# LayerNorm sums moved between engines in a two-layer convolution network of 16 images

## The chip, the cores and the metric

The kernel runs on one core of one Trainium2 chip. The metric is device time in microseconds (us) of one execution. The kernel before takes 2510.18 us (median of 3 runs, 2499.67 to 2511.11). TensorE (PE in the profile) multiplies, VectorE (DVE), ScalarE (ACT) and GpSimd (POOL) do elementwise work, SyncE (SP) issues most transfers. Each engine runs its own instruction list strictly in order and is held to the others by semaphores.

## The reference, cut to what matters

```python
def _gn(v, G=32, eps=1e-5):      # GroupNorm: mean and variance over 24 channels and 32x32 pixels
    ...
def block(x, W1, b1, g1, beta1, W2, b2, g2, beta2, W3, b3):       # layer 0, channels last
    h = einsum('bhwc,oc->bhwo', transpose(x, (0, 2, 3, 1)), W1) + b1
    h = gelu(layernorm(h, g1, beta1), approximate=False)          # LayerNorm over the 768 channels
    h = einsum('bhwc,oc->bhwo', h, W2) + b2
    h = gelu(layernorm(h, g2, beta2), approximate=False)
    h = einsum('bhwc,oc->bhwo', h, W3) + b3
    return transpose(h, (0, 3, 1, 2))
def se(x, W, b):                                                  # layer 1: squeeze and excite
    z = einsum('bc,oc->bo', x.mean(axis=(2, 3)), W) + b
    return x * clip(z / 6 + 0.5, 0, 1)[:, :, None, None]
x = x + block(_gn(x), ...)       # x: (16, 768, 32, 32) float32
x = x + se(_gn(x), W, b)
```

Every tensor is float32. The LayerNorm of an image needs, for each of its 1024 pixels ("tokens"), the variance over 768 channels. The mean is taken out of the weights and the bias beforehand, so that only the sum of squares over the channels is needed.

## The kernel before, in words

Channels lie on the 128 partitions, six blocks of them (`T` = 6), tokens along the free axis in two tiles of 512 (`TILES`, `TOK`). A block of three channel blocks by 512 tokens is one "quarter" of an image (`block(g, i)`, 128x1536 elements).

The images go in eight pairs. A pair is six **jobs** n (role r = n mod 6): layer W1 of the first image (r0) and of the second (r1), W2 of both (r2, r3), W3 of both (r4, r5). Jobs r0 to r3 are "fast": 7 products of quarters in the manner of Strassen, one per **step** k = 1 to 7. Jobs r4 and r5 are plain and have 8 steps. So a pair has 44 steps. In a step TensorE does 27 matmuls of 128x512 (L640, L642, L643): three channel blocks c ("planes" 0 to 2), three outputs, and three products of high and low halves of the numbers, since every operand is split into a high part, which ScalarE makes (`high`, L710), and the rest, which VectorE makes (`low`, L985). `low(n, j)` is the operand of step j+1 of a fast job.

Around this, for each fast job: ScalarE copies products out of PSUM (`copy_out`, L687); VectorE adds the later ones on top (`add(n, 0..2)`, L1020), which frees PSUM banks for steps 4, 7 and the next job's step 1; VectorE forms sums of input quarters (`t_sum`, L1011); then comes the LayerNorm:

- ScalarE squares a quarter (`square(n, 0..3)`, L700) into the one buffer `sq`, in the order of quarters 0, 3, 1, 2.
- GpSimd adds the three planes of `sq` into `sqsum[tile]` (`add`, L939): two instructions of 128x512 for squares 0 and 1, three for squares 2 and 3.
- TensorE sums over the channels (`ln_sum`, L552): four fp32 matmuls with 128 columns of `sqsum` as weights and a column of ones as moving data, so that 512 sums come out as 128x4. It stands in the next job, before plane 1 of steps 2 (tile 0) and 3 (tile 1); `small_at` has the places.
- VectorE scales it (`ln_var`, L1025), GpSimd raises it to the power -0.5 (`ln_rstd`, L948).
- SP stores the 512 values to HBM (L428), waits, and loads them back to all 128 partitions (`bc`, L433): `spread_rstd`, in SP's list at steps 3 and 4 of the next job.
- VectorE multiplies (`normalise(n, 0..3)`, L1031), ScalarE applies gelu (L717) for the job after.

SP's list holds also the weight chunks (`load_chunk`, L408, one of 1152 KB per step, four steps ahead of its use), image loads (`load_x`, L372, four of 768 KB), extra planes for statistics (`load_stats`, L390), residuals, and rows of the second layer's weight `LW` (`load_lw`, L458). Waits of one item hold up all later ones.

Squeeze and excite of an image: VectorE makes its GroupNorm statistics (`gn_...`), `squeeze_input` (L1114) makes 768 means, `spread_means` stores them (L437) and loads them to all partitions (`m_all`, L442), six `squeeze` instructions (L1123) multiply them with the rows of `LW`, `gate` (L1130 to L1139) makes the gains, `excite` (ScalarE, L732) applies them and issues the output transfers. For the first image of a pair this lies in r5 (steps 4 to 8), for the second one in the next pair's r0 (steps 3 to 7) and its r1 (excite).

The order on every engine is written out by hand, step by step, in `job_fast` and `job_plain` of ScalarE and VectorE, in the loop over jobs of SP and GpSimd, and in `small_at` for TensorE. In pair 0 the weights W1, W2 and W3 are also transposed, split and stored (`W2_...`, `W3_JOB`).

Of the kernel before, what the change touches and what calls it, by code (L numbers as in the profile page):

```python
# [149 lines left out]
W3_JOB = 2  # L150
STAGES = 4
# [4 lines left out]
XS_LOAD = {(4, 8): (0,), (5, 1): (1,), (5, 3): (2,), (5, 4): (3,), (5, 6): (4,), (5, 7): (5,)}  # L156


def program(nc, x, W1, b1, g1, beta1, W2, b2, g2, beta2, W3, b3, LW, Lb, out):
# [9 lines left out]
    with ctx:  # L169
# [93 lines left out]
        lw_loaded = [sem(f"lw_loaded{r}") for r in range(T)]  # L263
        r_stored = [sem(f"r_stored{i}") for i in range(TILES)]
# [5 lines left out]
        pool_step = sem("pool_step")  # L270
# [27 lines left out]
        sum_made = sem("sum_made")  # L298
# [64 lines left out]
        def _(sp):  # L363
# [61 lines left out]
            def spread_rstd(n, tile):  # L425
                count = fasts(n)
                sp.wait_ge(rstd_ready, 2 * count + tile + 1)
                sp.dma_start(r_dram[tile].rearrange("(p b) -> p b", p=P), lnr[:, tile, :]).then_inc(r_stored[tile], 16)  # L428
                sp.wait_ge(r_stored[tile], 16 * (count + 1))
                wait(sp, norm_ready, 4 * count)  # L430
                if role(n) == 0 and n > 0:
                    sp.wait_ge(z_ready, 6 * image_of(n))
                sp.dma_start(bc[:, tile, :], r_dram[tile].partition_broadcast(P)).then_inc(bc_loaded[tile], 16)  # L433

            def spread_means(im):
                sp.wait_ge(xse_ready, im + 1)
                sp.dma_start(m_dram.rearrange("(p t) -> p t", p=P), se[:, 0, :]).then_inc(m_stored, 16)  # L437
                sp.wait_ge(m_stored, 16 * (im + 1))
                if im == 0:
                    wait_pieces(sp, N_W2 + N_W3 - 1)  # L440
                wait(sp, z_ready, T * im)
                sp.dma_start(m_all[:], m_dram.partition_broadcast(P)).then_inc(m_loaded, 16)  # L442
# [1032 lines left out]
```

## Time and profile before

| | |
|---|---|
| three runs | 2499.67, 2510.18, 2511.11 us |
| the profiled execution | 2511.47 us, its span 2509.7 us |
| TensorE, busy share | 94% (10260 matmuls) |
| VectorE | 70% |
| ScalarE | 53% |
| GpSimd | 29% |
| mean granted clock of TensorE | 0.972 |

Matmuls are pipelined: their durations overlap, and the time from one start to the next is what counts. A row of the timeline gives start, duration, engine, line, operation, output<-inputs, form and count, and in brackets how long the engine sat idle before it and what ended that. PEclk is the clock that was granted to TensorE: 1.00 is 2.4 GHz, 0.50 is 1.2 GHz, and a mean between them a mixture.

### The profile page before, as it was taken

Reading aid. Unit: us, or ns where it says so; the run is one execution under the profiler, and the core shown is the slowest. Engines: PE = TensorE matmul, PEld = TensorE weight load, DVE = VectorE, ACT = ScalarE, POOL = GpSimd, SP = SyncE. Lnnn points to the kernel's source line nnn. Section 1 sums busy time; section 2 is a strip of 40 time slices with the busy share of each in tenths; the row PEclk is TensorE's granted clock in tenths of the full one; section 3 lists DMA queues with packets and bytes.
Section 4 is the critical chain, followed back from the end, with each engine's and each line's share of the span. In section 5 each row is a group of like instructions: output and inputs, shape, how many; then the busy total and the mean of one; then the engine's idle time right before and its main releaser. Section 6 shows DMA issues by size and latency. Waiting matters only on the chain.

```text
span 2509.7 us, 27066 instructions
## 1 busy us (share of the span) xinstructions
PE 2360.9 (94%) x10260; PEld 1957.6 (78%) x10260; DVE 1752.9 (70%) x1952; ACT 1340.8 (53%) x1416; POOL 738.2 (29%) x427
## 2 busy tenths in 40 slices
PE   5889998999989999899999999899998999989995
PEld 4777886888878888688877888788886888868884
DVE  7777686766857667674867757776686766867655
ACT  4666435663467625575347643575535664357621
POOL 1333203441034400354004530154202532034410
PEclk9999999999989999999999999999999999999997
DMA  6678557675676737757386673766648675576723
GB/s 250 242 284 284 210 189 262 208 248 170 231 281 190 256 128 288 251 187 245 120 317 243 214 240 131 297 228 223 240 142 303 204 240 189 198 295 204 261 72 119
DMA packets 165872, 557.45 MB, mean 222 GB/s; under 512 B 23280, under 2 KB 31728, under 8 KB 132464
## 3 DMA queue, kind: packets, MB, share of 16 engines
q1 hardware_dynamic: 140592, 508.52, 57.9%
q10 hardware_dynamic: 25152, 47.21, 5.3%
q8 instruction: 82, 1.34, 0.2%
q14 instruction: 46, 0.38, 0.0%
HBM read 483.94 MB, written 71.74 MB: 221 GB/s over the span
## 4 chain that ended last, share of the span: by engine, by line
PE 44%; DMA 20%; DVE 12%; POOL 8%; ACT 7%; issue 5%; SPq 2%; ACTq 0%; POOLq 0%; DVEq 0%
PE products L640 14%; PE products L643 14%; PE products L642 14%; POOL sqsum L939 7%; DMA r_dram<-scal 5%; DMA m_dram<-scal 4%; DMA out<-grp 4%; DMA bc<-r_dram 3%; PE small L552 2%; DVE grp L1020 2%; DVE grp L1031 2%; ACT sq L700 2%; ACT grp L732 2%; DMA sq<-in_L_conv_W 2%; DVE a_lo L985 2%
## 5 line engine op out<-in xcount | busy, mean ns | idle before, releaser
L640 PE MATMUL products<-a_hi,wr 128*128 128x512 f32 x3168 | 1264.6, 399 | 80.9 <-DVE grp L1020 68.4
L643 PE MATMUL products<-a_lo,wr 128*128 128x512 f32 x3168 | 1248.1, 394 | 0.0
L642 PE MATMUL products<-a_hi,wr 128*128 128x512 f32 x3168 | 1247.2, 394 | 0.0
L985 DVE TENSOR_TENSOR a_lo<-grp,a_hi 128x1536 fp32r<-128x1536 f32 x288 | 541.9, 1882 | 350.8 <-ACT a_hi L710 349.0
L640 PEld LDWEIGHTS products<-a_hi,wr 128*128 128x128 f32 x3168 | 605.6, 191 | 215.3 <-issue 83.6
L710 ACT ACTIVATE a_hi<-grp 128x1536 fp32r<-128x1536 f32 x288 | 427.6, 1487 | 593.0 <-PE products L643 458.9
L643 PEld LDWEIGHTS products<-a_lo,wr 128*128 128x128 f32 x3168 | 603.0, 190 | 129.7
L642 PEld LDWEIGHTS products<-a_hi,wr 128*128 128x128 f32 x3168 | 605.1, 191 | 122.4
L939 POOL TENSOR_TENSOR sqsum<-sqsum,sq 128x512 f32<-128x512 f32 x256 | 477.8, 1866 | 162.9 <-ACT sq L700 147.9
L717 ACT ACTIVATE grp<-grp,vec 128x512 f32<-128x512 f32 x384 | 284.1, 806 | 185.5 <-DVE grp L1031 185.5
L1031 DVE TENSOR_TENSOR grp<-grp,bc 128x1536 f32<-128x1536 f32 x128 | 226.1, 1776 | 139.3 <-DMA bc<-r_dram 139.2
L939 POOL TENSOR_TENSOR sqsum<-sq 128x512 f32<-128x512 f32 x64 | 132.3, 2067 | 641.2 <-ACT sq L700 641.2
L700 ACT ACTIVATE sq<-grp 128x1536 f32<-128x1536 f32 x128 | 190.3, 1487 | 217.2 <-DVE grp L1020 186.3
L1011 DVE TENSOR_TENSOR grp<-grp 128x1536 f32<-128x1536 f32 x128 | 262.8, 2053 | 8.9 <-ACT grp L717 6.4
L687 ACT ACTIVATE grp<-products,vec 128x512 f32<-128x512 f32 x384 | 233.9, 679 | 8.7 <-PE products L643 8.7
L952 POOL TENSOR_TENSOR scal<-scal 128x1 f32<-128x1 f32 x16 | 8.7, 547 | 696.6 <-DVE scal L1104 696.6
L1020 DVE TENSOR_TENSOR grp<-products,grp 128x1536 f32<-128x1536 f32 x96 | 168.0, 1751 | 23.0 <-PE products L643 22.3
L1045 DVE SCALAR_TENSOR_TENSOR grp<-products,vec,grp 128x512 f32<-128x512 f32 x192 | 131.9, 741 | 42.6 <-PE products L643 42.6
L948 POOL TENSOR_TENSOR scal<-scal 128x4 f32<-128x4 f32 x64 | 109.5, 1711 | 137.5 <-DVE scal L1025 127.6
L552 PEld LDWEIGHTS small<-ones,sqsum 128*128 128x128 f32 x512 | 124.3, 325 | 13.7 <-issue 11.8
L732 ACT ACTIVATE grp<-grp,scal 128x1024 f32<-128x1024 f32 x90 | 105.1, 1231 | 52.3 <-DVE scal L1139 42.9
L725 ACT ACTIVATE grp<-grp,scal 128x1536 f32<-128x1536 f32 x61 | 99.4, 1668 | 46.5 <-DVE scal L1108 46.5
(99 smaller groups left out, 762.1 us busy)
## 6 DMA issues: line engine op xcount, KB each, us to landing
wr<-w_dram SPq DMA_DIRECT2D x249, 1152.0 KB, 6.9
grp<-in_x SPq DMA_DIRECT2D x64, 768.0 KB, 9.0
grp<-in_x SPq DMA_DIRECT2D x32, 1536.0 KB, 11.5
out<-grp ACTq DMA_DIRECT2D x60, 768.0 KB, 6.6
xs<-in_x SPq DMA_DIRECT2D x42, 512.0 KB, 6.2
bc<-r_dram SPq DMA_DIRECT2D x64, 256.0 KB, 5.0
xs<-in_L_conv_W SPq DMA_DIRECT2D x35, 384.0 KB, 9.7
sq<-in_L_conv_W SPq DMA_DIRECT2D x32, 384.0 KB, 4.2
```

What stands on the lines that cost most here:

```text
L640: nc.tensor.matmul(acc, hi, a_hi[:, a, c, :], start=(fresh and c == 0), stop=False, skip_group_check=True)
L642: nc.tensor.matmul(acc, lo, a_hi[:, a, c, :], start=False, stop=False, skip_group_check=True)
L643: mm = nc.tensor.matmul(acc, hi, a_lo[:, a, c, :], start=False, stop=(c == HALF - 1), skip_group_check=True)
L687: nc.scalar.activation(dst[:, o, :], products[:, HALF * banks(n, k) + o, :], ACT.Identity, bias=bias[layer][:, c:c + 1], scale=1.0).then_i ...
L700: nc.scalar.activation(sq[:], block(target(n), i), ACT.Square).then_inc(sq_ready, 1)
L710: nc.scalar.activation(a_hi[:, m % OPS], operand(n, j), ACT.Copy).then_inc(hi_ready, 1)
L717: g = nc.scalar.activation(t[:, o, :], t[:, o, :], ACT.Gelu, bias=bet[layer][:, c:c + 1], scale=gam[layer][:, c:c + 1])
L939: nc.gpsimd.tensor_tensor(total, a, b, ALU.add).then_inc(pool_step, 1)
L985: nc.vector.tensor_tensor(a_lo[:, m % OPS], operand(n, j), a_hi[:, m % OPS].bitcast(F32), ALU.subtract) \
L1011: nc.vector.tensor_tensor(*args, ALU.subtract).then_inc(t_made, 1)
L1020: nc.vector.tensor_tensor(t, products[:, HALF * g:HALF * (g + 1), :], t, ALU.add).then_inc(add_ready, 1)
L1031: nc.vector.tensor_tensor(t, t, bc[:, tile, :].unsqueeze(1).to_broadcast([P, HALF, TOK]), ALU.mult) \
```

## The change

Four edits, made together:

1. The additions of squares go from GpSimd to VectorE (`square_sum`), with the same ten instructions per fast job; each waits by semaphore for the one before.
2. `ln_sum` becomes one fp32 matmul with a column of ones as weights and `sqsum` (128x512) as moving data. The 512 sums come out on one partition. It now stands at plane 0 of steps 2 and 3. `ln_var` scales them there (1x512), and a new transfer turns them into 128x4 for the power.
3. The small transfers (the new one, the store and the broadcast of rstd, and both of `spread_means`) are issued by GpSimd, which waits for each and takes the two tiles one after the other.
4. Squeeze and excite move: in r5 one to two steps earlier, for the second image partly later, into r1 (`squeeze` 5, `gate`) and r2 (`excite`). `load_x` of a pair's second image moves from step 2 of r0 to step 8 of the r5 before, behind that step's weight chunk; the loads of statistics planes and the preparation of W3 move by a step or two.

```diff
 def small_at(n):
     if n > 0 and fast(n - 1):
-        found += [(2, 1, ("ln0", n - 1)), (3, 1, ("ln1", n - 1))]
+        found += [(2, 0, ("ln0", n - 1)), (3, 0, ("ln1", n - 1))]
     if r == 5:
+        found += [(2, 0, ("yg1", 2 * q)), (2, 2, ("yg2", 2 * q))]
         if q + 1 < PAIRS:
-            found += [(2, 1, ("gx1", 2 * q + 2)), (3, 1, ("gx2", 2 * q + 2))]
-        found += [(2, 1, ("yg1", 2 * q)), (3, 1, ("yg2", 2 * q))]
+            found += [(2, 1, ("gx1", 2 * q + 2)), (3, 0, ("gx2", 2 * q + 2))]
+W3_MAKE = {0: 0, 1: 1, 2: 2, 3: 4, 4: 6, 5: 8, 6: 10, 7: 12}
-XS_LOAD = {(4, 8): (0,), (5, 1): (1,), (5, 3): (2,), (5, 4): (3,), (5, 6): (4,), (5, 7): (5,)}
+XS_LOAD = {(4, 8): (0,), (5, 1): (1,), (5, 4): (2,), (5, 5): (3,), (5, 7): (4, 5)}
 # SP
-                    if n > 1 and fast(n - 1) and k in (3, 4):
-                        spread_rstd(n - 1, k - 3)
-                    if (r, k) == (0, 2) and q > 0:
-                        load_x(2 * q + 1)
+                    if (r, k) == (5, 8) and nxt:
+                        load_x(2 * q + 3)
                     if r == 5:
-                        if k == 4:
-                            spread_means(2 * q)
-                        if k == 6:
+                        if k == 5:
                             load_lw(2 * q, 4, 6)
                     if r == 0 and q > 0:
-                        if k == 4:
-                            spread_means(2 * q - 1)
 # TensorE
             def ln_sum(n, tile):
                 claim("small", ln_read, 2 * fasts(n) + tile + 1)
-                pe.wait_ge(sum_made, 2 * fasts(n) + tile + 1)
-                for b in range(BLK):
-                    mm = nc.tensor.matmul(small[:, b:b + 1], sqsum[:, tile, b:TOK:BLK], ones[:, 0:1], ...)
-                mm.then_inc(ln_made, 1)
+                pe.wait_ge(sq_used, 4 * fasts(n) + tile + 3)
+                nc.tensor.matmul(small[0:1, :], ones[:, 0:1], sqsum[:, tile, :], ...).then_inc(ln_made, 1)
 # ScalarE, fast jobs: excite(2q - 1, 0) from r0 step 7 to r1 step 3, excite(2q - 1, 1) from r1 to r2 step 2;
 # plain job r5: excite(2q, 0) and (2q, 1) from steps 7, 8 to 6, 7
 # GpSimd
             def ln_rstd(n, tile):
-                pool.wait_ge(ln_read, 2 * fasts(n) + tile + 1)
-                wait(pool, r_stored[tile], 16 * fasts(n))
+                count = fasts(n)
+                pool.wait_ge(ln_read, 2 * count + tile + 1)
+                pool.dma_start(lnv[:, tile, :], bc[0:1, tile, :]).then_inc(v_turned[tile], 16)
+                pool.wait_ge(v_turned[tile], 16 * (count + 1))
                 nc.gpsimd.tensor_tensor(lnr[:, tile, :], lnv[:, tile, :], mhalf, ALU.pow).then_inc(rstd_ready, 1)
+                pool.wait_ge(rstd_ready, 2 * count + tile + 1)
+                wait(pool, norm_ready, 4 * count)
+                pool.dma_start(r_dram[tile]..., lnr[:, tile, :]).then_inc(r_stored[tile], 16)
+                pool.wait_ge(r_stored[tile], 16 * (count + 1))
+                if role(n) == 0 and n > 0:
+                    pool.wait_ge(z_ready, 6 * image_of(n))
+                pool.dma_start(bc[:, tile, :], r_dram[tile].partition_broadcast(P)).then_inc(bc_loaded[tile], 16)
 # VectorE
+            def square_sum(n, no):
+                tile = (0, 1, 0, 1)[no]
+                total, first = sqsum[:, tile, :], no < 2
+                dve.wait_ge(sq_ready, 4 * fasts(n) + no + 1)
+                ...
+                terms = [(sq[:, 0, :], sq[:, 1, :]), (total, sq[:, 2, :])] if first else \
+                    [(total, sq[:, o, :]) for o in range(HALF)]
+                for s, (a, b) in enumerate(terms):
+                    wait(dve, sq_step, ...)
+                    op = nc.vector.tensor_tensor(total, a, b, ALU.add)
+                    ...
             def ln_var(n, tile):
-                nc.vector.tensor_scalar(lnv[:, tile, :], small[:, 0:BLK], 1.0 / C, EPS_LN, ...)
+                nc.vector.tensor_scalar(bc[0:1, tile, :], small[0:1, :], 1.0 / C, EPS_LN, ...)
 # job_fast(n), VectorE, after the change ("late": the job before was fast; r0's squeeze is that of the image before)
+  k1: t_sum 2, square_sum(n-1, 2), low 2, [r1: squeeze 5]
+  k2: t_sum 3, ln_var(n-1, 0), square_sum(n-1, 3), low 3, [r1: gate]
+  k3: add 0, ln_var(n-1, 1), low 4, t_sum 4
+  k4: normalise(n-1, 0), low 5, square_sum(n, 0)
+  k5: low 6, normalise(n-1, 1), normalise(n-1, 2), [r0: squeeze 0 to 2]
+  k6: add 1, normalise(n-1, 3), low(n+1, 0), [r0: squeeze 3]
+  k7: square_sum(n, 1), add 2, low(n+1, 1), t_sum(n+1, 1), [r0: squeeze 4]
```

The last lines sum up the order in place of its diff. Before, normalise 1 stood in step 4, r0's squeeze 4 and 5 in step 6, and its gate in step 7; nothing of `square_sum` was there. In r5 (VectorE) the six squeezes go from steps 6 and 7 to steps 4, 5 and 6, and `squeeze_input` from step 4 to 3.

## Rows read from the trace of the kernel before

**Rows 1.** Windows, one per job of pair 5; columns PE, PEld, DVE, ACT, POOL busy, PEclk, DMA, GB/s
```profile
1574.72:1621.11 46.39, 37.87 (x172) 31.15 (x170) 29.00 (x45) 20.54 (x21) 5.17 (x4) 0.95 0.87 322
1621.11:1678.72 57.61, 57.16 (x232) 47.21 (x233) 45.03 (x35) 41.13 (x42) 28.30 (x14) 0.92 0.71 241
1678.72:1727.58 48.86, 48.51 (x207) 40.18 (x205) 36.41 (x23) 34.99 (x40) 26.12 (x13) 0.97 0.56 180
...
sum 302.74, PE 292.74 PEld 243.07 DVE 211.68 ACT 164.14 POOL 91.89; mean PE 48.79 PEld 40.51 DVE 35.28 ACT 27.36 POOL 15.31
```

**Rows 2.** Timeline of TensorE in job 30 (r0 of pair 5)
```profile
1574.72 0.39 PE L640 MATMUL products<-a_hi,wr 128*128 128x512 f32 x1
...
1576.76 0.39 PE L640 MATMUL products<-a_hi,wr 128*128 128x512 f32 x1
...
1621.11 0.77 PE L640 MATMUL products<-a_hi,wr 128*128 128x512 f32 x1 [8.52 <-DVE grp L1020]
```

**Rows 3.** Timeline of TensorE at two channel sums, jobs 33 and 31
```profile
1735.74 1.80 PE L552 MATMUL small<-ones,sqsum 128*128 128x1 f32 x8
1737.40 0.47 PE L640 MATMUL products<-a_hi,wr 128*128 128x512 f32 x1
...
1638.79 2.00 PE L552 MATMUL small<-ones,sqsum 128*128 128x1 f32 x8 [0.46 <-POOLq L943]
```

**Rows 4.** Waits of TensorE: engine, line, waited for, total us, times, longest
```profile
PE products L640 <- DVE grp L1020: 68.4, 18, 9.4
```

**Rows 5.** Chain that ended last: start, us, what
```profile
387.21 15.47 DMA m_dram<-scal
...
1575.70 14.83 DMA out<-grp
...
1596.99 15.15 DMA m_dram<-scal
...
2200.37 15.73 DMA m_dram<-scal
```

**Rows 6.** The one wide fp32 matmul, at the end: its timeline row and window
```profile
2486.09 2.93 PE L669 MATMUL products<-m_all,ones 128*128 128x512 f32 x4 [2.21 <-DVE m_all L1437]
...
2486.10:2489.00 2.90, 2.90 (x4) 1.16 (x4) 0.00 (x0) 0.00 (x0) 0.00 (x0) 0.50 0.00 0
```

**Rows 7.** Timeline of VectorE in job 30
```profile
1592.37 0.28 DVE L1114 TENSOR_SCALAR scal<-scal 128x6 f32<-128x6 f32 x1
...
1616.57 0.96 DVE L1123 SCALAR_TENSOR_TENSOR xs<-xs,m_all 128x768 f32<-128x768 f32 x1 [9.79 <-DMA m_all<-m_dram]
```

**Rows 8.** Timeline of SP's transfers in job 29 (r5 of the pair before)
```profile
1544.98 0.33 SPq L437 DMA_DIRECT2D m_dram<-scal  x1
1548.11 0.33 SPq L442 DMA_DIRECT2D m_all<-m_dram  x1
```

**Rows 9.** Landing times of the rstd store (L428), then of its broadcast (L433)
```profile
DMA to landing us min/median/max: 1.4/5.2/10.4
...
DMA to landing us min/median/max: 3.0/5.0/6.8
```

**Rows 10.** Lines by form: busy us, mean ns of one, idle before
```profile
L985 DVE TENSOR_TENSOR a_lo<-grp,a_hi 128x1536 fp32r<-128x1536 f32 x288 | 541.9, 1882 | 350.8 <-ACT a_hi L710 349.0
L1011 DVE TENSOR_TENSOR grp<-grp 128x1536 f32<-128x1536 f32 x128 | 262.8, 2053 | 8.9 <-ACT grp L717 6.4 <-ACT grp L725 1.2 <-DVE grp L1011 0.5
L948 POOL TENSOR_TENSOR scal<-scal 128x4 f32<-128x4 f32 x64 | 109.5, 1711 | 137.5 <-DVE scal L1025 127.6 <-POOL sqsum L939 9.8
L1200 DVE TENSOR_TENSOR xs<-grp,xs 128x384 fp32r<-128x384 f32 x16 | 8.6, 574 | 1.3 <-ACT xs L777 1.3
```

**Rows 11.** Timeline of VectorE, job 32: two `t_sum`, the first beside GpSimd's adds
```profile
1681.71 2.33 DVE L1011 TENSOR_TENSOR grp<-grp 128x1536 f32<-128x1536 f32 x1 [0.44 <-ACT grp L717]
...
1688.10 1.75 DVE L1011 TENSOR_TENSOR grp<-grp 128x1536 f32<-128x1536 f32 x1
```

**Rows 12.** Timeline of GpSimd: the power of one tile beside a `t_sum`
```profile
1697.70 2.46 POOL L948 TENSOR_TENSOR scal<-scal 128x4 f32<-128x4 f32 x1 [1.21 <-DVE scal L1025]
```

More of the change, by code:

```diff
@@ L578, in turn_half @@
                 pe.wait_ge(raw_loaded, 16 * loaded)
-                claim("small" if no % 2 else "turn", half_used, no + 1)
+                claim(half_bank(no), half_used, no + 1)
                 for o in range(HALF):
@@ L588, in turns @@
                         turn_half(no, W2_RAW, 2, no // 4 + HALF * (no // 2 % 2), no % 2)
-                elif n == W3_JOB and c == 2 and k <= 6:
-                    for no in (2 * k - 2, 2 * k - 1):
+                elif n == W3_JOB and c == (1 if k == 1 else 2):
+                    for no in range(W3_MAKE[k - 1], W3_MAKE[k]):
                         turn_half(12 + no, W3_RAW, 3, no // 2, no % 2)
@@ L817, in job_fast @@
                         square(n, 0)
+                        if r == 1 and q > 0:
+                            excite(2 * q - 1, 0)
                     if k == 4:
@@ L926, in _ @@
                                     pattern=[[PPG, P // PPG], [0, PPG]], channel_multiplier=-1).then_inc(const_ready, 2)
-            def add(n, no):
-                tile = (0, 1, 0, 1)[no]
-                total, first = sqsum[:, tile, :], no < 2
-                pool.wait_ge(sq_ready, 4 * fasts(n) + no + 1)
-                if first:
-                    wait(pool, ln_made, 2 * fasts(n) + tile - 1)
-                terms = [(sq[:, 0, :], sq[:, 1, :]), (total, sq[:, 2, :])] if first else \
-                    [(total, sq[:, o, :]) for o in range(HALF)]
-                for s, (a, b) in enumerate(terms):
-                    wait(pool, pool_step, 10 * fasts(n) + (0, 2, 4, 7)[no] + s)
-                    nc.gpsimd.tensor_tensor(total, a, b, ALU.add).then_inc(pool_step, 1)
-                pool.wait_ge(pool_step, 10 * fasts(n) + (2, 4, 7, 10)[no])
-                pool.nop(nofuse=True).then_inc(sq_used, 1)
-                if not first:
-                    pool.nop(nofuse=True).then_inc(sum_made, 1)
@@ L1262, in job_fast @@
                         t_sum(n, 2)
+                        if late:
+                            square_sum(n - 1, 2)
                         if r == 0:
@@ L1267, in job_fast @@
                         low(n, 2)
+                        if r == 1 and q > 0:
+                            squeeze(prev, 5, 6)
                     if k == 2:
@@ L1290, in job_fast @@
                         low(n, 5)
-                        if late:
-                            normalise(n - 1, 1)
+                        square_sum(n, 0)
                     if k == 5:
@@ L1358, in job_plain @@
                             normalise(n - 1, k - 4)
-                    if k == 4 and r == 5 and nxt:
-                        x_stats(q, 2)
+                        else:
+                            squeeze(im, 2 * (k - 4), 2 * (k - 3))
                     if k == 6:
```

147 lines of the change are left out of this document (75 added, 72 removed).

## The prediction, on record before the changed kernel ran

> **What bounds the kernel now.** I read the windows by job first (their sum is one pair), then TensorE's waits, then TensorE's timeline at the two kinds of places where it loses time.
>
> One pair of images takes 302.74 us [rows 1]. A step is 27 matmuls; nine of them start within 1576.76 - 1574.72 = 2.04 us, so they are 0.2267 us apart [rows 2], a step is 6.12 us, and 44 steps are 269.3 us. TensorE is the bound, and 33.4 us per pair are lost to it:
> - eight channel sums. One holds the products up for 1737.40 - 1735.74 = 1.66 us [rows 3]; with the slower first matmuls behind it I take 1.75, so 14.0 us.
> - one wait of 8.5 us before step 7 of r0, for `add(n, 1)` [rows 2]. All waits for `add` make 68.4 us in 18 [rows 4]; the chain of waits passes the late store behind this one in seven pairs, first at 387 and last at 2200 us [rows 5], so 7 x 8.5 = 60 of it.
> - half clock: r1 has a mean granted clock of 0.92 and r2 of 0.97 [rows 1], so 0.08 x 57.61 + 0.03 x 48.86 = 6.1 us of work lost. It falls to 1.2 GHz behind the 8.5 us wait, and at sums that came late, as the one of 1638.79, which had waited 0.46 us for GpSimd's additions [rows 3].
> - the rest, 4.8 us, are the small GroupNorm sums and short waits.
>
> VectorE has work for 211.7 of 302.7 us, but it is in order and waits much: in r2 it is busy 36.4 of 48.9 us [rows 1].
>
> **The change part by part.** All terms go against the profiled execution, 2511.5 us (span 2509.7); the median of the runs, 2510.2, is 1.3 us less, nothing beside the bounds below.
>
> *The channel sum.* The trace has one wide fp32 matmul: 768 columns in 2.93 us at a granted clock of 0.50 [rows 6]; 512 columns at full clock are 2.93 x 512/768/2 = 0.98 us. With the same 0.09 behind it I take 1.07 in place of 1.75: 0.68 x 64 sums = 44, of which I count 42, since two or three sums lie in waits. Bounds: 0.78 (two passes of 0.39, the duration of a single product matmul in [rows 2]), which is 18 more; and 1.75 if weight loads are exposed, which is no gain.
>
> *Squeeze of the second image.* VectorE stands 9.79 us before the first `squeeze`, for the broadcast means [rows 7]. `squeeze_input` was done at 1592.65 [rows 7]. But SP waited for a store of the images (1575.70 + 14.83) until 1590.53, then issued four image loads and weights, and the store of the means, issued at 1596.99 behind them on the same queue, took 15.15 us [rows 5]. In r5, with an idle queue, it took 1548.11 - 1544.98 = 3.13 us [rows 8]. On GpSimd's queue I expect 1592.7 + 1 + 3.1 + 1 + 5.0 (the median of the rstd broadcast, the nearest row of a full broadcast [rows 9]) = 1602.8, before VectorE gets there (1616.57 - 9.79 = 1606.8). Three squeezes of 0.88 follow, so `add(n, 1)` starts at 1609.4 and not 1619.2; TensorE would want it done by 1612.4 and gets it at 1611.2. The next in line after that is `add(n, 2)`, with 1.4 us to spare. So the 8.5 us go, and the half clock behind them, which I take as 2.7 of the 4.6 us in r1: 7 x 11.2 = 78. If the queue gives no relief, 0.
>
> *Additions on VectorE.* 320 instructions of 128x512. From 574 ns for 384 elements [rows 10] and 1.75 us for 1536 alone [rows 11], one is 0.574 + 128 x 1.02 ns = 0.70 us: 224 us. `ln_var` grows from 4 to 512 elements, 0.5 x 64 = 32. Back comes what GpSimd's additions take from VectorE: `t_sum` takes 2.33 us beside them and 1.75 alone [rows 11]; against 1.75 the means of [rows 10] hold 288 x 0.13 + 128 x 0.30 = 76 us. Net 180 us, 5.6 per fast job. The Trainium skill, "SBUF — State Buffer", section "Who interferes with whom", states that a VectorE instruction with two SBUF inputs and a GpSimd one that reads SBUF shut each other out of a shared port; the trace agrees (2.33 against 1.75). Without that relief the net would be 256 us.
>
> What lies on the path? In r2 VectorE would be busy some 42 of 47.5 us. I followed its list by hand, with t from the start of step 1, step 2 at 6.1, step 3 at 13.3, step 7 at 38.7, next job at 44.8. `low 6` can't end before 31.5 (ScalarE's `copy_out` after step 4, then `high`). From there: `normalise` 1 and 2, `add 1` (36.6, wanted at 38.7), `normalise` 3, `low`, `square_sum` 1, `add 2` (43.1, wanted at 44.8), `low`, `t_sum` 1 and 2, `square_sum` 2: 50.7, and TensorE's sum for tile 0 wants it at 44.8 + 6.1 = 50.9. So it closes with 0.2 us to spare where nothing else is in the list, and r1 with `squeeze` 5 and r0's late end misses it by some 0.4. I take 0.5 us for each of 28 jobs: +14. Bounds: 0, and 2.8 (half of the added 5.6) or +78. Half of the half clock at late sums goes, since the additions no longer wait behind another engine's: (6.1 - 2.7)/2 x 7 = 12; I count 13 with pair 0.
>
> *The rstd chain on GpSimd.* `ln_var` of tile 0 ends at t = 8. One tile then holds GpSimd for T = turn + power + store + issues, and the broadcast lands z later. Tile 1 waits for tile 0, so its broadcast lands at 8 + 2T + z. VectorE's `normalise` 2 can wait until about 35 before `add 1` makes step 7 late. Of T, the power is 1.71 us [rows 10]; a store of 2 KB takes 1.4 to 10.4, median 5.2 [rows 9], but mostly with weights ahead of it on SP's queue; the store of means on an idle queue took 3.13 [rows 8]. The turn and an issue by GpSimd have no row; I bound each turn by the store's 1.4 and 5.2. With 3.1 for both and 0.7 for issues T = 8.6, and with z = 5.0 tile 1 lands at 30.2: hidden by 5 us. So 0. With 5.2 twice T = 12.8 and it lands at 38.6.
> The Trainium skill, "DMA: Bandwidth & Descriptors", section "Anatomy of one DMA — SWDGE (gpsimd) path", gives a transfer issued by GpSimd about 2 us fixed; T would be an estimated 6.4, also hidden. No row here shows a transfer that GpSimd issued.
>
> *SP's list.* `load_x` now stands in r5's step 8, where it waits for the stores of the first image. `excite` stands one step of 6.1 us earlier in the list; I take 4.5, so the store of 1575.70 that landed at 1590.5 [rows 5] would land near 1586. Then 3.1 MB of image and the weights of r0's step 5 must pass: 4.2 MB at 322 GB/s [rows 1] is 13.2 us, 1586 + 1 + 13.2 = 1600.2, and step 5 starts at about 1599.3. In r0 of before these weights were ahead of the image. I take 1.2 us in seven pairs: +8 (bounds 0 and 6 us, +42). Without SP's own waits for rstd the other weights come no later. W3's preparation over eight steps, ScalarE's `excite` in r1 and r2 and the moved GroupNorm sums I cost at nothing: ScalarE has 14 us free in r2 and r1's transfers have a step to land; if that cover is gone, `copy_out` 1 makes step 5 of r2 late by up to 4 us, +28.
>
> Sum: 2511.5 - 42 - 78 - 13 + 14 + 8 = 2400.5. Forecast **2400 us**; its own range, with the first two unknowns at moderate values, is 2365 to 2435.
>
> **The rivals.**
> - *Everything hides.* No added wait appears, and all late sums are on time: without +14, +8 and with the other 12 of half clock and some 10 of short waits gone: 2356. For it: GpSimd's contention is gone from VectorE. Against: 0.2 us to spare in the best job.
> - *VectorE becomes the bound*, with half of its added 5.6 us per job visible, and dips of the clock: 2400 + 64 = 2464. For it: r2's 12.5 us of idle time are waits that stay. Against: most of these waits are on ScalarE's `high`, which itself waits on TensorE.
> - *The sum costs what it did* (the one-column weights load as slowly, or the fp32 passes don't overlap): 2442.
> - *Slower: the rstd chain on GpSimd decides.* Two tiles one after the other, three transfers each. It decides from T = (35 - 8 - 5)/2 = 11; each us of T beyond costs 2 us in 28 jobs. Both small transfers at the median of 5.2 [rows 9], 2.46 for the power (which it took beside a `t_sum` [rows 12]) and 0.7 for issues give T = 13.6; tile 1 lands at 40.2, 5.2 us late, 28 x 5.2 = 146: 2546. For it: one engine now takes both tiles in turn and waits for every landing, where SP issued and VectorE waited. Against: that median has SP's queue in it. The Trainium skill, "SBUF — State Buffer", section "Who interferes with whom", says that a GpSimd-issued transfer starves while VectorE runs a 2-port instruction. In this kernel's terms: if each of three issues waits out one VectorE instruction of 1.75 us, T = 8.6 + 5.3 = 13.9, which is 2400 + 162 = 2562. No row here shows it, and VectorE's instructions of this kernel's fast jobs are mostly of two inputs, so I hold it for less likely.
>
> **How the numbers follow.** Forecast 0.50, everything hides 0.17, VectorE bound 0.17, sum as before 0.05, chain on GpSimd 0.11 (0.03 of it by starved transfers). The range 2335 to 2490 takes the floor with the sum at 0.78 us and most of the VectorE case, and leaves out the last. About 0.5% (12.6 us) is what a measurement here tells from no change: faster means under 2498. Faster: all of the first, second and fourth, and 0.12 of the third, 0.84; same 0.06 (0.05 of the third, 0.01 of the chain); slower 0.10.
>
> **What would show it.** Right: no wait of `add(n, 1)` in r0 and `squeeze` 0 without a gap; a step with a channel sum lasts 7.2 us and not 7.9; VectorE busy about 1930 us; `t_sum` at 1.75 throughout; broadcasts land before `normalise` 2 asks. Wrong: gaps before `normalise` that end with the broadcast's landing (chain), TensorE waiting at its sums for `square_sum` by more than 1 us (VectorE), waits for weights in r0 (SP), or a sum of 1.7 us.

## The result, and the profile after

The changed kernel takes 2564.28 us (median of 4 runs, 2558.32 to 2571.13), the kernel before 2510.64 beside it: ratio 1.0222, 95% interval 1.0192 to 1.0253. It is slower by 2.2%; forecast was 2400 us, and the time lies above the range. The profiled execution took 2558.32 us, the least of the four; its span is 2556.5. Every experiment below ran beside the kernel before, whose median there was 2501 to 2506 us, so the ratios are what can be compared.

The page, busy times and the costliest groups that matter here (busy us, mean ns of one, then idle time before them and who ended it):

```profile
span 2556.5 us, 26250 instructions
...
PE 2342.7 (92%) x9876; PEld 1850.5 (72%) x9876; DVE 1896.8 (74%) x2272; ACT 1342.2 (52%) x1416; POOL 278.4 (11%) x329
...
L987 DVE TENSOR_TENSOR grp<-grp 128x1536 f32<-128x1536 f32 x128 | 224.1, 1751 | 7.6 <-ACT grp L693 5.9
...
L530 PE MATMUL small<-sqsum,ones 128*1 128x512 f32 x128 | 66.1, 598 | 13.4 <-DVE sqsum L1009 13.1
```

VectorE has more work (1896.8 us), and `t_sum` (L987) is down to its undisturbed 1.75 us [rows 10, 11]. A channel sum (L530, two records of 0.6 us) is cheap. The loss is elsewhere: in the windows of pair 5 (one line per job; r1, r2 and r3 shown, then the sum; columns as in [rows 1]) r2 grew from 48.86 to 53.90 us, though VectorE is idle there for 14.8 us and GpSimd for 45.5. (The first two windows of [rows 1] meet at step 7 of r0 and not where r1 starts: 172 matmuls are six steps of 27 and some small ones. So 57.61 us is that step and r1 together; r1 alone took 48.7, and r2 stands there as it is.)

```profile
1652.51:1705.11 52.60, 46.89 (x194) 36.43 (x193) 41.25 (x41) 32.98 (x36) 8.41 (x8) 0.97 0.60 202
1705.11:1759.01 53.90, 47.75 (x194) 36.42 (x193) 39.12 (x31) 35.67 (x39) 8.38 (x8) 0.97 0.61 193
1759.01:1813.75 54.74, 48.99 (x194) 37.63 (x193) 38.37 (x31) 31.61 (x36) 9.37 (x8) 0.94 0.64 219
...
sum 306.87, PE 289.25 PEld 228.65 DVE 229.84 ACT 164.31 POOL 36.13; mean PE 48.21 PEld 38.11 DVE 38.31 ACT 27.39 POOL 6.02
```

The waits (engine, line, waited for: total us, times, longest) name the chain. GpSimd waits for each turn and each store, VectorE for the broadcasts, TensorE for `add` and for `copy_out`:

```profile
POOL scal L911 <- DMA scal<-bc: 275.4, 64, 7.8
POOL bc L918 <- DMA r_dram<-scal: 263.5, 64, 9.1
DVE grp L1026 <- DMA bc<-r_dram: 258.7, 55, 13.3
...
PE products L616 <- DVE grp L996: 85.9, 29, 5.3
...
PE products L616 <- ACT grp L663: 27.4, 19, 4.3
```

One job shows how it goes: r2 of pair 5 (job 32), which starts at 1705.11. First GpSimd's timeline (start, us, instruction, and in brackets the idle time before it): turn, power, store and broadcast of tile 0, and only then those of tile 1.

```profile
1716.40 0.55 POOL L909 DMA_DIRECT2D scal<-bc  x1 [28.07 <-DVE bc L1020]
1718.34 2.62 POOL L911 TENSOR_TENSOR scal<-scal 128x4 f32<-128x4 f32 x1 [1.40 <-DMA scal<-bc]
1721.26 0.59 POOL L914 DMA_DIRECT2D r_dram<-scal  x1 [0.29 <-POOL scal L911]
1730.10 0.55 POOL L918 DMA_DIRECT2D bc<-r_dram  x1 [8.24 <-DMA r_dram<-scal]
1730.63 0.55 POOL L909 DMA_DIRECT2D scal<-bc  x1
1736.68 2.38 POOL L911 TENSOR_TENSOR scal<-scal 128x4 f32<-128x4 f32 x1 [5.50 <-DMA scal<-bc]
1739.36 0.61 POOL L914 DMA_DIRECT2D r_dram<-scal  x1 [0.29 <-POOL scal L911]
1741.42 0.55 POOL L918 DMA_DIRECT2D bc<-r_dram  x1 [1.46 <-DMA r_dram<-scal]
```

Then VectorE's timeline: `normalise` 0 stands 9.81 us for tile 0's broadcast, and everything behind it in the list (`low` 5, `low` 6, `add` 1, L996) is late. Part of it comes by way of ScalarE: `gelu` 0 waits 3.41 us for `normalise` 0 and has `copy_out` 2 and `high` 6 behind it, and for that `high` (L686) VectorE's `low` 6 waits 2.40 us more.

```profile
1736.42 1.76 DVE L1026 TENSOR_TENSOR grp<-grp,bc 128x1536 f32<-128x1536 f32 x1 [9.81 <-DMA bc<-r_dram]
...
1743.57 1.76 DVE L961 TENSOR_TENSOR a_lo<-grp,a_hi 128x1536 fp32r<-128x1536 f32 x1 [2.40 <-ACT a_hi L686]
...
1747.60 1.76 DVE L1026 TENSOR_TENSOR grp<-grp,bc 128x1536 f32<-128x1536 f32 x1 [0.60 <-DMA bc<-r_dram]
1749.27 1.75 DVE L996 TENSOR_TENSOR grp<-products,grp 128x1536 f32<-128x1536 f32 x1
```

TensorE's timeline shows step 7 waiting for it:

```profile
1751.17 0.47 PE L616 MATMUL products<-a_hi,wr 128*128 128x512 f32 x1 [3.60 <-DVE grp L996]
```

What the small transfers met can be read from the trace's issue and landing times in that stretch (issue, landing, us between, engine, transfer):

```
1711.42 1716.45  5.02 SP   wr<-w_dram     weights, 1152 KB
1716.40 1718.27  1.87 POOL scal<-bc       turn of tile 0
1719.52 1726.10  6.57 SP   wr<-w_dram
1720.46 1731.06 10.59 ACT  out<-grp       image, 768 KB
1720.88 1732.93 12.06 ACT  out<-grp
1721.26 1729.81  8.55 POOL r_dram<-scal   store of tile 0, 2 KB
1726.82 1736.19  9.38 SP   wr<-w_dram
1730.10 1736.39  6.30 POOL bc<-r_dram     broadcast of tile 0
1730.63 1736.61  5.97 POOL scal<-bc       turn of tile 1
1732.94 1740.74  7.81 SP   wr<-w_dram
1739.36 1741.13  1.77 POOL r_dram<-scal   store of tile 1
```

The same 2 KB take 1.77 us or 8.55. The slow store had three bulk transfers of other queues in flight, 2.7 MB; the fast one had one, which landed 1.4 us later.

The trace's records of single DMA packets show where such a store spends its time. A store has 16 data packets of 128 bytes, none of which took over 0.06 us. With no bulk transfer (512 KB or more) in flight, the first one starts 1.17 us after the issue (median), and the store lands 0.37 us after its last packet; with three or more in flight it is 3.86 and 2.06 us. The turn, which goes from SBUF to SBUF, has the late start too (1.13 and 4.02 us, where nothing else of GpSimd's queue was in flight), but not the late end (0.31 and 0.39).

To weigh the parts I went through TensorE's records, took from each matmul's start the start of the one before and 0.2267 us [rows 2], and put the excess down to what stood between (us over the whole run, lost to each cause; three experiments beside):

```
                              before   after      e1      e5     e12
channel sums                   112.4    68.5   113.0    68.2    69.0
waits for VectorE's add, x1     68.4    88.0     6.1    20.1     3.8
half clock                      50.6    70.3    35.5    28.7    23.4
waits for copy_out               4.2    27.4     5.3     1.6     2.9
waits at the sums (squares)      5.4    13.4    16.0    22.9    25.6
waits for weights                3.8     4.6     4.8     2.6     4.1
start, GroupNorm, small         45.9    64.9    48.1    46.7    48.4
all                            290.7   337.1   228.8   190.8   177.2
span                          2509.7  2556.5  2448.2  2409.8  2396.5
```

The sums gave 44 us back; 46 more are lost than before all the same.

### The profile page after: what moved, and what is told of

The parts are those of the page before. It is cut to its first block, busy times and chain, and to the rows that moved or that the text cites. A ratio compares the mean times of both kernels' runs of the same rounds, so it can differ in the third digit from the quotient of the medians.

```text
span 2556.5 us, 26250 instructions
## 1 busy us (share of the span) xinstructions
PE 2342.7 (92%) x9876; PEld 1850.5 (72%) x9876; DVE 1896.8 (74%) x2272; ACT 1342.2 (52%) x1416; POOL 278.4 (11%) x329
## 4 chain that ended last, share of the span: by engine, by line
PE 26%; DVE 23%; DMA 22%; issue 19%; POOL 6%; ACT 4%; DVEq 0%; SPq 0%; ACTq 0%; POOLq 0%
DMA r_dram<-scal 9%; PE products L616 8%; PE products L618 8%; PE products L619 8%; DMA bc<-r_dram 5%; POOL scal L911 4%; DVE grp L987 4%; DVE sqsum L1009 3%; DVE grp L996 3%; DVE a_lo L961 3%; DMA xs<-in_x 3%; DMA m_all<-m_dram 2%; DMA m_dram<-scal 2%; ACT grp L693 2%; DVE grp L1040 1%
## 5 line engine op out<-in xcount | busy, mean ns | idle before, releaser
L686 ACT ACTIVATE a_hi<-grp 128x1536 fp32r<-128x1536 f32 x288 | 427.0, 1485 | 547.1 <-PE products L619 338.5
L961 DVE TENSOR_TENSOR a_lo<-grp,a_hi 128x1536 fp32r<-128x1536 f32 x288 | 504.6, 1752 | 183.1 <-ACT a_hi L686 175.9
L663 ACT ACTIVATE grp<-products,vec 128x512 f32<-128x512 f32 x384 | 233.9, 680 | 29.6 <-DMA out<-grp 21.2
L987 DVE TENSOR_TENSOR grp<-grp 128x1536 f32<-128x1536 f32 x128 | 224.1, 1751 | 7.6 <-ACT grp L693 5.9
L1009 DVE TENSOR_TENSOR sqsum<-sqsum,sq 128x512 f32<-128x512 f32 x256 | 176.3, 689 | 6.6
L996 DVE TENSOR_TENSOR grp<-products,grp 128x1536 f32<-128x1536 f32 x96 | 168.3, 1754 | 11.9 <-DVE sqsum L1009 7.9
L911 POOL TENSOR_TENSOR scal<-scal 128x4 f32<-128x4 f32 x64 | 133.0, 2078 | 275.4 <-DMA scal<-bc 275.4
L909 POOL DMA_DIRECT2D scal<-bc x64 | 35.2, 550 | 900.2 <-DVE bc L1020 896.6
L1049 DVE BATCH_NORM_STATS2 ystat<-grp 128x6 f32<-128x512 f32 x192 | 119.7, 679 | 0.0
L530 PE MATMUL small<-sqsum,ones 128*1 128x512 f32 x128 | 66.1, 598 | 13.4 <-DVE sqsum L1009 13.1
## 6 DMA issues: line engine op xcount, KB each, us to landing
xs<-in_L_conv_W SPq DMA_DIRECT2D x35, 384.0 KB, 14.8
```

The costliest lines, as they stand in the source:

```text
L663: nc.scalar.activation(dst[:, o, :], products[:, HALF * banks(n, k) + o, :], ACT.Identity, bias=bias[layer][:, c:c + 1], scale=1.0).then_i ...
L686: nc.scalar.activation(a_hi[:, m % OPS], operand(n, j), ACT.Copy).then_inc(hi_ready, 1)
L911: nc.gpsimd.tensor_tensor(lnr[:, tile, :], lnv[:, tile, :], mhalf, ALU.pow).then_inc(rstd_ready, 1)
L961: nc.vector.tensor_tensor(a_lo[:, m % OPS], operand(n, j), a_hi[:, m % OPS].bitcast(F32), ALU.subtract) \
L987: nc.vector.tensor_tensor(*args, ALU.subtract).then_inc(t_made, 1)
L996: nc.vector.tensor_tensor(t, products[:, HALF * g:HALF * (g + 1), :], t, ALU.add).then_inc(add_ready, 1)
```

## The experiments

The theory is that the rstd chain on GpSimd is too long ("chain"), because its small transfers share the DMA engines with the bulk transfers ("shared engines"). The rivals: VectorE has too much work, moving the transfers to GpSimd made them slow by itself, or the additions cost.

**e1: the old channel sum, and so no turn.** All else as in the changed kernel.

```diff
-    pool.dma_start(lnv[:, tile, :], bc[0:1, tile, :]).then_inc(v_turned[tile], 16)
-    pool.wait_ge(v_turned[tile], 16 * (count + 1))
-    matmul(small[0:1, :], ones[:, 0:1], sqsum[:, tile, :])
+    for b in range(BLK): matmul(small[:, b:b + 1], sqsum[:, tile, b:TOK:BLK], ones[:, 0:1])
```

> The changed kernel with the old channel sum (four matmuls with sqsum as weights, 128x4 out), so that GpSimd's turning transfer is gone; all else as changed. Theory chain (the two tiles' rstd chains, one after the other on GpSimd, land too late): GpSimd holds a tile for about 8 us and not 13, tile 1 lands in time, the waits for add fall from 84 us to about 20, those for copy_out by 12, half clock by 25, while 64 sums cost 44 us more: about 2505 us (2490 to 2520). Theory VectorE (its added work makes add late): the waits stay and the sums are added: about 2595 us.

Measured 2452.33 us, ratio to the kernel before 0.9812 (0.9789 to 0.9834). That is 38 us below the range that the chain theory gave. The waits for `add` and `x1` are all but gone (6.1 us), and VectorE, with as much work as in the changed kernel but `ln_var`, waits only 34 us for broadcasts. The VectorE theory falls; the turn costs more than the sum gives.

```profile
L1028 DVE TENSOR_TENSOR grp<-grp,bc 128x1536 f32<-128x1536 f32 x128 | 221.0, 1749 | 34.3 <-DMA bc<-r_dram 34.1
```

**e2: rstd used later.** The changed kernel with `normalise` 0 behind `low` 5 and `square_sum` 0, and `normalise` 2 behind `add` 1.

```diff
-    normalise(n - 1, 0); low(n, 5); square_sum(n, 0)
+    low(n, 5); square_sum(n, 0); normalise(n - 1, 0)
-    normalise(n - 1, 1); normalise(n - 1, 2); ...; add(n, 1); normalise(n - 1, 3)
+    normalise(n - 1, 1); ...; add(n, 1); normalise(n - 1, 2); normalise(n - 1, 3)
```

> The changed kernel with the same instructions, but what uses the broadcast rstd stands later: on VectorE normalise 0 behind low 5 and square_sum 0, normalise 2 behind add 1; on ScalarE gelu 0 behind copy_out 2 and high 6. Theory chain: the late landings no longer hold add 1 or copy_out 2; waits for add fall by 65 us, for copy_out by 12, half clock by 20: about 2465 us (2445 to 2490). Theory VectorE: its list is as long as before: 2555 to 2575 us.

Measured 2509.3 us, ratio 1.0029 (1.0005 to 1.0054): between the two expectations. Step 7 no longer waits; but tile 1 lands about 41.5 us into a job, `normalise` 2 waits for it there, and `add` 2 behind it makes step 1 of the next job late. The wait moved by one `add`:

```profile
DVE grp L1025 <- DMA bc<-r_dram: 192.4, 45, 8.5
PE products L616 <- DVE grp L995: 101.1, 26, 10.2
```

**e3: only the additions on VectorE**, in the kernel before.

```diff
-    op = nc.gpsimd.tensor_tensor(total, a, b, ALU.add)      # add(n, 0..3), GpSimd
+    op = nc.vector.tensor_tensor(total, a, b, ALU.add)      # square_sum, at the changed kernel's places
```

> The kernel before with edit 1 alone: the squares are added by VectorE, at the places of the changed kernel. The old channel sum, SP's transfers and the old places of squeeze and excite stay. Theory chain: the additions cost little, since the contention with GpSimd goes: 2495 to 2525 us. Theory VectorE: this edit carries the loss: 2545 to 2575 us, with waits for add in r1 to r3.

Measured 2489.23 us, ratio 0.9950 (0.9933 to 0.9968). This part alone gains half a per cent; r0's wait before step 7 stays (58 us in all), as it should. The VectorE theory, by which this edit carries the loss, falls here too.

**e4: only the means on GpSimd**, in the kernel before.

```diff
-    if k == 4: spread_means(2 * q - 1)      # SP, r0
+    spread_means(2 * q - 1)                 # GpSimd, behind y_rstd
```

> The kernel before with one part of edit 3 alone: the two transfers of the means (spread_means) are issued by GpSimd. Both theories: the wait of add 1 in r0 goes with the half clock behind it, 7 x 11.7 = 82 us: about 2430 us (2420 to 2450). If GpSimd's queue is held up by the images as SP's is: about 2500 us.

Measured 2459.2 us, ratio 0.9826 (0.9808 to 0.9844): 43 us, not 80. VectorE's wait for the means is down to 6.9 us in all, the waits before step 7 fell by 59 us; but `add` 2 was next, and its waits before step 1 rose to 29:

```profile
PE products L627 <- DVE grp L1018: 37.8, 17, 5.0
DVE xs L1121 <- DMA m_all<-m_dram: 6.9, 6, 2.3
```

**e5: a sixth of the weights' bytes.** Five of the six planes of each step's weights are left out of its load, so the products are not the layer's; the time is what counts here.

```diff
-    sp.dma_start(wr[:, i % W_SLOTS].bitcast(F32), src)
+    sp.dma_start(wr[:, i % W_SLOTS, 0, 0, :].bitcast(F32), src[:, 0, 0, :])
```

> The changed kernel, but each load of a step's weights moves a sixth of its bytes (one plane of six), so most products are made with old weights; nothing else differs. Theory 'shared engines' (small transfers are slow because bulk transfers of the other queue are in flight): turn and store land in 1.8 to 2.0 us, the broadcast in 3.3 to 3.6, T falls to about 7.1, tile 1 lands near t = 8 + 14.2 + 3.4 = 25.6, and the waits before step 7 (84 us), those for copy_out (27) and some 20 of the half clock go: 2420 to 2450 us. Rival 'GpSimd's own issue' (its transfers are slow by themselves, or held up beside VectorE's two-input instructions): the medians stay at 4.3 to 5.2 and the time at 2540 to 2565.

Measured 2410.2 us, ratio 0.9622 (0.9603 to 0.9641), 10 us below the range of "shared engines". Nothing of GpSimd's or VectorE's list was touched, and the waits for `add` and `x1` fell from 88 to 20 us, those for `copy_out` from 27 to 2. The transfers (KB each, median us from issue to landing), of the changed kernel and then, below TensorE's wait for `add`, of e5:

```profile
wr<-w_dram SPq DMA_DIRECT2D x249, 1152.0 KB, 6.7
...
bc<-r_dram POOLq DMA_DIRECT2D x64, 256.0 KB, 5.3
...
scal<-bc POOLq DMA_DIRECT2D x64, 2.0 KB, 5.2
r_dram<-scal POOLq DMA_DIRECT2D x64, 2.0 KB, 4.3
```

```profile
PE products L616 <- DVE grp L996: 19.8, 21, 2.6
...
wr<-w_dram SPq DMA_DIRECT2D x249, 192.0 KB, 2.4
...
bc<-r_dram POOLq DMA_DIRECT2D x64, 256.0 KB, 3.7
...
scal<-bc POOLq DMA_DIRECT2D x64, 2.0 KB, 3.2
r_dram<-scal POOLq DMA_DIRECT2D x64, 2.0 KB, 2.4
```

They did not fall to the 1.8 to 2.0 us expected of every one: images and the chain's own broadcasts are still in flight. Of the turns issued in e5 with no other transfer in flight all 16 landed in 1.82 to 1.95 us. That GpSimd's issue is slow by itself falls. That bulk transfers of other queues hold the small ones up is shown; through which shared part is not, since the packet records do not name the DMA engine, and fewer bytes also relieve the memory. Only the late start is common to turn and store.

**e6: two tiles overlapped.** GpSimd issues the turn of tile 1 before it waits for tile 0's store.

```diff
-    turn(0); power(0); store(0); wait; broadcast(0); turn(1); power(1); store(1); wait; broadcast(1)
+    turn(0); power(0); store(0); turn(1); wait; broadcast(0); power(1); store(1); wait; broadcast(1)
```

> The changed kernel, with GpSimd issuing the turn of tile 1 before it waits for the store of tile 0. Chain theory: tile 1 lands 4 to 5 us sooner, so the waits of 3.6 to 4.8 us before step 7 of r1 to r3 mostly go (84 to about 20 us), with some 20 of half clock: 2465 to 2490 us. If instead VectorE's amount of work set the time: 2545 to 2565.

Measured 2513.71 us, ratio 1.0033 (1.0017 to 1.0050): 47 us less than the changed kernel, where 74 to 99 were expected. Tile 1 lands at 37.6 us into a job (median) and not at 41.2; tile 0 is as late as it was, and `copy_out` waits 35 us behind `gelu` 0.

**e7: e6, and `normalise` 0 and its gelu one place later.**

```diff
-    normalise(n - 1, 0); low(n, 5); square_sum(n, 0)          # VectorE
+    low(n, 5); square_sum(n, 0); normalise(n - 1, 0)
-    copy_out(n, 1); gelu(n - 1, 0); copy_out(n, 2); high(n, 6); gelu(n - 1, 1)      # ScalarE
+    copy_out(n, 1); copy_out(n, 2); high(n, 6); gelu(n - 1, 0); gelu(n - 1, 1)
```

> The kernel of e6, and the first normalisation and its gelu one place later in VectorE's and ScalarE's lists. Chain theory: a late tile 0 no longer holds up low 5 and low 6, the rest of the chain's waits goes: 2410 to 2450 us, which would be the fastest so far. VectorE theory: as e6, or 10 us slower.

Measured 2465.4 us, ratio 0.9846 (0.9818 to 0.9874), 15 us above the range expected. The 35 us for `copy_out` went with the gelu that stood ahead of it. Some 37 us of waits for `add` 1 before step 7 are left, 29 of them in r3; `normalise` 2, which waits for tile 1, stands ahead of that `add`.

**e8: e3 with the new sum and its turn**, store and broadcast on SP as before.

```diff
+    pool.dma_start(lnv[:, tile, :], bc[0:1, tile, :]).then_inc(v_turned[tile], 16)
+    pool.wait_ge(v_turned[tile], 16 * (fasts(n) + 1))
     nc.gpsimd.tensor_tensor(lnr[:, tile, :], lnv[:, tile, :], mhalf, ALU.pow)      # then SP: spread_rstd
```

> The kernel of e3 (before, squares added by VectorE) with the one-matmul channel sum and its turn by a DMA of GpSimd; store and broadcast stay on SP. Chain theory (the turn is what costs, whoever issues the rest): 44 us come back at TensorE, but each tile is 5 to 6 us later where the broadcast was already waited for: 2489 - 44 + 60 to 160 = 2505 to 2605. Rival (moving store and broadcast to GpSimd is what cost): 2440 to 2460.

Measured 2489.83 us, ratio 0.9942 (0.9924 to 0.9961), against e3's 0.9950: the 40 us that the sum gives (106.7 in e3 to 66.7 here, by the account above) are lost in waits and half clock, and neither expectation was met. The turn costs some 40 us here and some 147 in the changed kernel (44 plus the 4.1% between e1 and it). One difference between the two is who waits: here GpSimd can turn tile 1 while SP waits for tile 0's store. There are others (the places of squeeze and excite, the means, the image loads), so this is not shown to be the reason.

**e9: e7, and `normalise` 2 behind `add` 1.**

```diff
-    normalise(n - 1, 2); ...; add(n, 1); normalise(n - 1, 3)
+    ...; add(n, 1); normalise(n - 1, 2); normalise(n - 1, 3)
```

> The kernel of e7, with the third normalisation behind add 1 (as in e2). In e7 tile 1's broadcast lands 36 to 42 us into a job and VectorE asks for it at about 36; here it asks at about 40, while add 2 keeps its place in the list. Chain theory: the 37 us of waits before step 7 and some 10 of half clock go: 2415 to 2435 us, the fastest so far. Rival (as in e2, what is won at step 7 is lost at the next job's step 1 behind add 2): 2455 to 2475.

Measured 2442.3 us, ratio 0.9764 (0.9748 to 0.9779): faster than all so far, by less than expected, since 26 us of waits came back behind `add` 2.

**e10: e9, and `normalise` 0 behind `low` 6.**

```diff
-    normalise(n - 1, 0); low(n, 6); normalise(n - 1, 1)
+    low(n, 6); normalise(n - 1, 0); normalise(n - 1, 1)
```

> The kernel of e9, with the first normalisation also behind low 6 (tile 0 landed up to 6 us after VectorE asked for it in r2 and r3 of e7, and low 6 stood behind it). Chain theory: 2405 to 2430 us. Rival (VectorE gets too much to do between low 6 and add 1, so step 7 is late by the two normalisations' 3.5 us in 21 jobs, less what e9 waits there): 2440 to 2490.

Measured 2454.32 us, ratio 0.9803 (0.9787 to 0.9819): the rival's time, but not by its mechanism. VectorE waits 40.3 us for broadcasts where e9 waits 108.9, and TensorE waits only 1 us before step 7, where the rival put the loss. What grew against e9, by some 5 to 7 us each, are the waits for `add` 2 before step 1, those at the sums, and half clock. Fewer waits on an engine are no gain by themselves.

**e11: e9, and `normalise` 3 behind `add` 2.**

```diff
-    normalise(n - 1, 3); low(n + 1, 0); square_sum(n, 1); add(n, 2); low(n + 1, 1)
+    low(n + 1, 0); square_sum(n, 1); add(n, 2); normalise(n - 1, 3); low(n + 1, 1)
```

> The kernel of e9, with the fourth normalisation behind add 2 (in e9 add 2 made step 1 of the next job late by 26 us in all, with two normalisations between add 1 and it). Chain theory: these 26 us and some 5 of half clock go, less what low of the next job's second operand loses: 2410 to 2430 us. Rival (the list is full there: what add 2 wins the next operand loses): 2435 to 2450.

Measured 2422.68 us, ratio 0.9683 (0.9659 to 0.9708), the time that the chain theory gave; of the 26 us before step 1, 15 are left.

**e12: e11, and the first residual's load at step 6 of r3 in place of step 2** (with semaphores of its own for each image).

```diff
-    if (r, k) == (3, 2): load_residual(2 * q)
+    if (r, k) == (3, 6): load_residual(2 * q)
```

> The kernel of e11, with the load of the first image's residual (1.5 MB) four steps later in r3, behind the chain's transfers and not ahead of them. Theory 'shared engines': in r3 turn, store and broadcast of tile 0 (5.6, 5.2 and 5.3 us in e9) fall towards 2, 3 and 4, and its first normalisation no longer waits 6 us: 5 to 25 us less than e11. Rival (these transfers are not what holds them up): turn and store of r3 stay above 5, and the time is e11's within 5 us, or above it if r4 then waits for the residual.

Measured 2399.49 us, ratio 0.9595 (0.9571 to 0.9618), the fastest of all, and 23 us less than e11, as "shared engines" had it. GpSimd's timeline in r3 of pair 5 (job 33), e11 and then e12; the job starts at 1659.15 and at 1647.72:

```profile
1670.49 0.54 POOL L909 DMA_DIRECT2D scal<-bc  x1 [24.95 <-DVE bc L1030]
1676.97 3.68 POOL L913 TENSOR_TENSOR scal<-scal 128x4 f32<-128x4 f32 x1 [5.93 <-DMA scal<-bc]
...
1686.40 0.55 POOL L922 DMA_DIRECT2D bc<-r_dram  x1 [4.31 <-DMA r_dram<-scal]
```

```profile
1659.04 0.54 POOL L909 DMA_DIRECT2D scal<-bc  x1 [24.99 <-DVE bc L1030]
1661.02 2.58 POOL L913 TENSOR_TENSOR scal<-scal 128x4 f32<-128x4 f32 x1 [1.44 <-DMA scal<-bc]
...
1668.13 0.55 POOL L922 DMA_DIRECT2D bc<-r_dram  x1 [2.33 <-DMA r_dram<-scal]
```

From the turn's issue to the broadcast's issue 15.9 us became 9.1, by moving two transfers of 1536 KB out of the way (3 MB in all; the expectation gives the size of one).

## Why the prediction was wrong

**The step that failed** is "The rstd chain on GpSimd", costed at 0 with T = 8.6. Three things in it were off.

*The size of T.* In the 28 jobs behind a fast one (pairs 1 to 7), T (turn's issue to the end of the broadcast's issue) has a median of 11.9 us for tile 0 and 13.7 for tile 1, and tile 1 lands at 41.2 and not at 30.2. I had dismissed the 5.2 us median of the store [rows 9] as "SP's queue" and taken 3.1 from one store on an idle queue [rows 8]. What e5 and e12 showed in its place: what delays them is mostly what other queues have in flight. Of the changed kernel's turns and stores, those issued with no bulk transfer in flight took a median of 1.99 and 1.73 us, with one 4.58 and 2.83, with three or more 5.81 and 7.25. Their own queue counts too: eight turns had nothing but the chain's own broadcast of 256 KB in flight, right ahead of them, and took a median of 3.7, where nine with nothing in flight took 1.9. The power took 2.08 us on average, not 1.71. The median that I set aside was the right row: with it the prediction had itself found T = 12.8 and tile 1 at 38.6, and did not count it.

*The start.* I let the chain begin at t = 8, when `ln_var` of tile 0 ends; the median is 10.2.

*The limit.* I asked only when `normalise` 2 must have tile 1 (t of about 35), and found that it decides from T = 11. VectorE asks for tile 0 earlier, with `low` 5 and `low` 6 behind it and, on ScalarE, `gelu` 0 ahead of `copy_out` 2. In 21 jobs (r1 to r3 of pairs 1 to 7) it asks at t = 20.8 and goes on at 29.7 (medians): it stood 161 us there, and 38 at `normalise` 2. e2, e7 and e9 together show both places: each had to be moved.

The slower rival (T = 13.6, 2546 us, chance 0.11) had the right chain and nearly the right T, and tile 1 at 40.2. That its time came so near is part luck: it put the whole loss at `normalise` 2, where VectorE waits longer than at `normalise` 0 in r1 alone (26 us against 14; in r2 and r3 together 12 against 147), and it took all of a late landing for lost time.

**The Trainium skill's rule** of a GpSimd-issued transfer that starves ("SBUF — State Buffer", "Who interferes with whom"), which I priced within the slower rival at 2562 us: the time came out near it, but by the other mechanism. Of 13 stores of the changed kernel issued with nothing in flight 11 landed in 1.72 to 1.78 us (the other two, in 2.6 and 3.0, had loads issued right behind them), seven of them with VectorE in `low`, `t_sum` or `normalise` for 65% or more of the 1.5 us behind the issue. Starving is not seen here. That section of the Trainium skill itself gives a reason, which it calls inferred: a `tensor_tensor` with both inputs in SBUF takes only the shared read side, which hits GpSimd's own arithmetic, while making a transfer's descriptors needs the write side. On GpSimd's arithmetic the trace agrees: the power took a median of 1.03 us with no VectorE instruction of over 1 us beside it (10 of 64) and 2.43 where a long VectorE instruction ran beside it for over 1 us (44). The prediction held starving for less likely since VectorE's instructions here are mostly of two inputs, and that stands. The 2 us fixed of the Trainium skill's "DMA: Bandwidth & Descriptors" ("Anatomy of one DMA — SWDGE (gpsimd) path") agree with 1.7 to 2.0 us with nothing else in flight, and are less than half of the medians that the kernel meets (5.2 and 4.3). What I should have weighed is the section "Queues, rings and completion order" of that same page of the Trainium skill: each DMA engine serves the queues that have work in turn, packet by packet, so a queue of one's own is no engine of one's own. e5 and e12 agree with that much (the median turn from 5.2 to 3.2 us, the one of job 33 from 6.4 in e11 to 1.9 in e12, with bytes of other queues taken or moved away), and so does the late first packet; in what order one engine served the packets is shown by no run here.

The other steps:

- *Channel sum*, -42: 112.4 to 68.5 us, -44. Right, to the 1.07 us a sum.
- *Squeeze of the second image*, -78: `squeeze` 0 of job 30 waits 1.21 us in place of 9.79 [rows 7] (the line below is of the changed kernel), and r0's step 7 is late by 2.4 us in all. The means alone (e4) brought 43, because `add` 2, to which I gave 1.4 us to spare, was late by 4 per pair. In the whole change that is gone (e1: 6.1 us for all waits for `add` and `x1`), so the 78 is fair for the whole. Which edit relieves `add` 2 is open: the squeezes that stood ahead of it have moved as well.

```profile
1641.72 0.96 DVE L1118 SCALAR_TENSOR_TENSOR xs<-xs,m_all 128x768 f32<-128x768 f32 x1 [1.21 <-DMA m_all<-m_dram]
```

- *Additions on VectorE*, +14: VectorE's busy time is 1896.8 (I said about 1930), and the waits at the sums for squares grew by 8 us in the changed kernel and by 17 to 20 where the chain is out of the way (e5, e12). Right in size. e3, alone, gains 13 us; by the account it is half clock that falls most (50.6 to 33.6).
- *SP's list*, +8: the waits for weights rose by 0.8 us. It was nothing.
- *ScalarE*, 0 with "+28 if that cover is gone": the cover went, 23 us. Most of it (22 of 27 us, before step 6) was not the moved `excite`, as I had thought, but `gelu` 0, which waits for the late `normalise` 0 and stands ahead of `copy_out` (35 us in e6, none to speak of in e7, with `excite` where it was). At the place that I had named, step 5 of r2, TensorE lost 3.6 us: there ScalarE's `copy_out` does wait for the outputs of the moved `excite`, 21.2 us in five times.
- *Half clock*, -13 and the share of -78: it rose by 20 us, behind the new waits; the mean granted clock of r3 is 0.94. With the chain out of the way it falls to 28.7 (e5) and 23.4 (e12).

With the chain no longer late, the rest of the sum holds: e5, the changed kernel without most of the weights' bytes, takes 2410 us, and e12, all the work done, 2399.5, against a forecast of 2400. By the account, before to e12, the sums give 43 us, `add` and half clock together 92, and the waits at the sums cost 20; I had 42, 91 and 14, and 8 for SP's list, which came to nothing. So the other terms were near, but e12 has other lists than the changed kernel; it was not what was forecast, and that the two times meet within 1 us is luck.

What stays open: how far the 147 us of the turn in the changed kernel are its own landing and how far they are the order in which one engine waits for both tiles; overlapping the tiles gave back 47 (e6), and with store and broadcast on another engine the turn cost 107 less (e8), but e8 differs in more than the order.

## What to carry to other kernels

A chain of small transfers is priced by what else is in flight when each is issued; a queue of its own did not make it fast here. So take the median from the stretch where it will run, and move bulk that has slack out of its way. When a result comes later, find its first user in each engine's list, not the last one that can wait, and look at what stands behind that user. An engine that issues, waits and issues again for two independent pieces should have both under way before it waits for either.

## What the runs showed of the hardware

- Landing of a 2 KB transfer issued by GpSimd, changed kernel: 1.72 to 1.99 us with nothing else in flight (20 of 22), up to 9.4 beside weights, images and output on other queues. Its first packet starts 1.1 to 1.2 us after the issue (median) with no bulk transfer in flight, and some 4 us after it with three or more. A store to HBM then also lands later after its last packet (2.06 us against 0.37); a turn from SBUF to SBUF hardly does (0.39 against 0.31).
- One fp32 matmul of 512 columns with one column of weights leaves two records of 0.6 us, and the step that holds it grows by 1.07; four with 128 columns of weights each and one column of data cost 1.75.
